# Mending node rows in SBUF by one-hot products, in place of a gather and a scatter of the running rows

**Profiler page.** The page is one execution under the profiler, slowest core; times in us unless marked ns, Lnnn a source line. Parts: engine busy times, 40 slices in busy tenths (PEclk is TensorE's granted clock), DMA queues, the critical chain, the costliest instruction groups (busy, mean ns, idle before and its releaser), DMA issues.

```text
span 7081.5 us, 128398 instructions
## 1 busy us (share of the span) xinstructions
PE 5857.1 (83%) x37821; PEld 3594.0 (51%) x37822; DVE 5481.0 (77%) x16478; ACT 1242.6 (18%) x2469; POOL 4720.9 (67%) x4568
## 2 busy tenths in 40 slices
PE   2784558669999399996999969997899969999498
PEld 2663224435555255553555535554555545555376
DVE  9888998889999788775887768776787767777534
ACT  0442444201111011111111111111111110101022
POOL 0887777167777567776777767776677767777500
PEclk9876789879999699997999979998899979999799
DMA  1221225323333233332333323333334333333332
GB/s 53 81 81 60 86 95 180 103 73 110 116 110 117 71 116 129 121 126 87 128 128 124 123 93 129 125 123 115 99 129 128 121 107 112 121 126 121 130 121 84
DMA packets 276619, 779.06 MB, mean 110 GB/s; under 512 B 107978, under 2 KB 156904, under 8 KB 231048
## 3 DMA queue, kind: packets, MB, share of 16 engines
q1 hardware_dynamic: 90824, 491.76, 18.1%
q0 software_dynamic: 145920, 249.73, 14.0%
q10 hardware_dynamic: 39744, 36.19, 2.0%
HBM read 409.09 MB, written 368.25 MB: 110 GB/s over the span
## 4 chain that ended last, share of the span: by engine, by line
POOL 28%; PE 27%; DVE 19%; issue 18%; DMA 6%; DVEq 2%; ACT 0%; POOLq 0%; SPq 0%
POOL edge_rows L649 26%; PE psum L817 17%; DMA edge_rows<-table,src_i 4%; PE psum L875 4%; DVE edge_rows L1531 4%; DVE hot_area L1481 3%; DVE hot_area L1425 2%; PE psum L866 2%; PE psum L881 2%; DVE hot_area L1428 2%; POOL R L649 2%; DVE region L1232 1%; DVE region L1161 1%; DVE edge_rows L1161 1%; DVEq L1420 1%
## 5 line engine op out<-in xcount | busy, mean ns | idle before, releaser
L817 PE MATMUL psum<-region,hot_area 128*128 128x384 bf16 (+1 forms) x27600 | 4559.2, 327 | 181.6 <-DVE hot_area L1481 125.7
L817 PEld LDWEIGHTS psum<-region,hot_area 128*128 128x128 bf16 x27600 | 2675.6, 97 | 2064.4 <-DVE hot_area L1481 183.6
L649 POOL DMA_INDIRECT edge_rows<-table,src_i x2990 | 2977.2, 996 | 1036.4 <-issue 907.1
L1481 DVE TENSOR_SCALAR hot_area<-ids_row,node_id 128x512 bf16<-128x512 int16 x6900 | 2335.1, 362 | 205.3 <-PE psum L817 197.5
L1531 DVE SCALAR_TENSOR_TENSOR edge_rows<-edge_rows,key 128x128 f32<-128x128 f32 x3680 | 1261.5, 343 | 538.7 <-DMA edge_rows<-table,src_i 533.0
L653 POOL DMA_INDIRECT payload_sorted<-sorted_sb,dst_i x782 | 868.3, 1110 | 403.8 <-issue 237.8
L1066 ACT ACTIVATE region<-psum 128x384 f32<-128x384 f32 (+1 forms) x1104 | 454.3, 499 | 2033.9 <-PE psum L817 2032.2
L649 POOL DMA_INDIRECT edge_rows<-wide_table,dst_i x598 | 688.1, 1151 | 182.2 <-issue 182.2
L855 PE MATMUL psum<-hot_area 128*128 128x400 bf16 x992 | 245.0, 403 | 229.3 <-DVE hot_area L1428 226.4
L1066 ACT ACT_TABLE_LOAD x110 | 141.1, 1283 | 1509.6 <-PE psum L817 1508.6
L1440 DVE TENSOR_TENSOR region<-region,psum 128x512 f32<-128x512 f32 (+1 forms) x336 | 205.7, 628 | 235.8 <-PE psum L875 233.7
(11 more groups left out here) (288 smaller groups left out, 3606.1 us busy)
## 6 DMA issues: line engine op xcount, KB each, us to landing
running_d<-edge_rows SPq DMA_DIRECT2D x230, 1088.0 KB
hot_area<-pair_counts SPq DMA_DIRECT2D x34, 1600.0 KB
running_s<-edge_rows SPq DMA_DIRECT2D x46, 1088.0 KB
edge_rows<-table,src_i POOLq DMA_INDIRECT x2990
ids_row<-fetched_ids_d ACTq DMA_DIRECT2D x230, 128.0 KB, 3.0
R<-pair_counts SPq DMA_DIRECT2D x16, 1600.0 KB, 6.7
H<-hi_rows SPq DMA_DIRECT2D x47, 544.0 KB
pair_counts<-R SPq DMA_DIRECT2D x13, 1600.0 KB
```

The lines of the kernel that those rows point to most:

```text
L649: pool.indirect_dma_start(out=out_, out_offset=None, in_=table_, in_offset=bass.IndirectOffsetOnAxis(ap=index, axis=0)).then_inc(done, 16)
L817: last = nc.tensor.matmul(fetched_ps[s][j][:, 0:PARTS * width], node_hot[g][:, b, j * P:(j + 1) * P], parts[:, t, :, 0:width], start=t == ...
L1481: made = v.tensor_scalar(node_hot[g][:, b, 0:KP[s] * P], ids_row[s][:], node_id[:, t:t + 1], None, ALU.is_equal)
```

**Timings so far.**

- median of 3 runs: 7080.9 us (7080.41 to 7087.52)
- the profiled execution: 7083.32 us, its span 7081.5 us
- busy share: PE, DVE, POOL, ACT: 83%, 77%, 67%, 18%
- mean granted TensorE clock: 0.92
- chain of waits: POOL, PE, DVE, issue, DMA: 28%, 27%, 19%, 18%, 6%

**Task.**

```python
# L1: sum over the edges of a node
msg = attention[:, :, None] * Wh[dst]
h_prime = jnp.zeros_like(Wh).at[src].add(msg)
# L2: five rounds, silu between them
h = jnp.einsum('nd,od->no', x, W) + b
m = jax.ops.segment_max(h[src], dst, num_segments=n_nodes)
x = jnp.where(jnp.isneginf(m), 0.0, m)
```

**Modification.** The gather of 128 running rows, their mending and the scatter are gone. The node rows are gathered as soon as the last running rows have been stored. One-hots (25 tiles of 128x128, made on VectorE once the scan is done) say which node takes which partition's joined state; TensorE multiplies them with the joined rows into three banks of PSUM, and VectorE adds the product to the gathered rows (attention), or takes their maximum tile by tile, with a term of -BIG for the nodes that need no mending (rounds). In the rounds this is done for three groups before the first product of the next table is read, and then for group g+3 after group g's product has been read and, in the first four, split.

```diff
-                pool.wait_ge(state_ready, pass_no + 1)
                 pool.wait_ge(scan_slot_free, (pass_no + 1) * CHUNKS + RING)
-                pool.sem_inc(gathering, 1)
-                gather(fix_rows[:], running[order], fix_row[order][:], fix_read)
-                pool.wait_ge(fix_made, pass_no + 1)
-                pool.sem_inc(gathering, 1)
-                scatter(running[order], fix_row[order][:], fix_rows[:], fix_written)
-                pool.wait_ge(fix_written, (pass_no + 1) * 16)
                 pool.sem_inc(gathering, 1)
                 for g, (a, m) in enumerate(TILE_GROUPS):
                     for t in range(a, a + m):
                         gather(R[:, t, :], running[order], last_row[order][:, t:t + 1], nodes_read[g])
...
+            def spread_fixes(pass_no, groups):
+                for g in groups:
+                    a, m = TILE_GROUPS[g]
+                    pe.wait_ge(joined_copied, pass_no + 1)
+                    pe.wait_ge(fix_hots_made, pass_no + 1)
+                    if g >= FIX_RING:
+                        pe.wait_ge(nodes_fixed, pass_no * NTG + g - FIX_RING + 1)
+                    for j in range(m):
+                        last = nc.tensor.matmul(fix_ps[g % FIX_RING][:, j, :], fix_hot[:, a + j, :], joined,
+                                                start=True, stop=True)
+                    last.then_inc(fix_spread, 1)
...
-                        act.wait_ge(nodes_read[g], r * (16 * m) + 16 * m * (P_MAX + 1))
+                        act.wait_ge(nodes_fixed, r * NTG + P_MAX * NTG + g + 1)
                         nc.scalar.activation(R[:, a:a + m, :], R[:, a:a + m, :], ACT.Silu).then_inc(silu_made, 1)
...
+                if ahead:
+                    for g in range(FIX_RING):
+                        ahead(g)
                 for g in read_product(job, add):
                     dve.wait_ge(product_read, job * NTG + g + 1)
                     dve.sem_inc(table_ready, 1)
                     if g < early:
                         group_parts(g)
+                    if ahead and g + FIX_RING < NTG:
+                        ahead(g + FIX_RING)
                 for g in range(early, NTG):
                     group_parts(g)
...
+                for t in range(TILES):
+                    last = v.tensor_scalar(fix_hot[:, t, :], iota_nodes[:], fix_at[order][:, t:t + 1], None, ALU.is_equal)
+                last.then_inc(fix_hots_made, 1)
                 dve.wait_ge(state_T_made, pass_no + 1)
                 step(v.tensor_tensor_scan(joined_T[:, 1:], across[:], state_T_ps, neutral, reset, op))
                 dve.sem_inc(joined_T_made, 1)
                 dve.wait_ge(joined_made, pass_no + 1)
-                dve.wait_ge(fix_read, (pass_no + 1) * 16)
-                step(v.tensor_tensor(fix_rows[:], fix_rows[:], joined_ps, op))
-                dve.sem_inc(fix_made, 1)
+                step(v.tensor_copy(joined, joined_ps))
+                dve.sem_inc(joined_copied, 1)
                 if more:
                     first_hots(pass_no + 1)
...
+            def fix_group(pass_no, op, g):
+                a, m = TILE_GROUPS[g]
+                dve.wait_ge(nodes_read[g], 16 * m * (pass_no + 1))
+                dve.wait_ge(fix_spread, pass_no * NTG + g + 1)
+                got = fix_ps[g % FIX_RING]
+                if op == ALU.add:
+                    last = v.tensor_tensor(R[:, a:a + m, :], R[:, a:a + m, :], got[:, 0:m, :], ALU.add)
+                else:
+                    for j in range(m):
+                        last = v.scalar_tensor_tensor(out=R[:, a + j, :], in0=got[:, j, :], scalar=unfixed[:, a + j:a + j + 1],
+                                                      in1=R[:, a + j, :], op0=ALU.add, op1=ALU.max)
+                last.then_inc(nodes_fixed, 1)
```

More of the change, by code:

```diff
@@ L55 @@
 ZERO_ROW = PAD_EDGES
-SPARE = PAD_EDGES + 1
-SCAN_ROWS = SPARE + P
+SCAN_ROWS = ZERO_ROW + 1
+FIX_RING = 3
 WIDE = D + HEADS
@@ L244, in build @@
         take = carver(edge_rows[:])
+        fix_hot = take([TILES, P])
+        take = carver(edge_rows[:])
         cells_T = [take([TILES * P]) for u in range(2)]
@@ L297, in build @@
         end_of_first = [sb("end_of_first_s", [P, 1]), sb("end_of_first_d", [P, 1])]
-        fix_row = [sb("fix_row_s", [P, 1], I32), sb("fix_row_d", [P, 1], I32)]
+        fix_at = [sb("fix_at_s", [P, TILES]), sb("fix_at_d", [P, TILES])]
+        unfixed = sb("unfixed", [P, TILES])
+        node_part = [sb("node_part_first", [P, TILES], I32), sb("node_part_last", [P, TILES], I32)]
         unbroken = [sb("unbroken_s", [P, P]), sb("unbroken_d", [P, P])]
@@ L304, in build @@
         diag = sb("diag", [P, P])
+        iota_nodes = diag
         state = sb("state", [P, D])
         joined_T = sb("joined_T", [P, P + 1])
-        fix_rows = sb("fix_rows", [P, D])
+        joined = iota_i[:].bitcast(F32)
         logit = sb("logit", [P, K, HEADS])
@@ L336, in build @@
         joined_ps = bank[4][:, 0:P]
+        fix_ps = [bank[5 + r][:, :].rearrange("p (j d) -> p j d", j=GROUP) for r in range(FIX_RING)]
         unbroken_ps = bank[4][:, 0:P]
@@ L425, in build @@
         joined_made = sem("joined_made")
-        fix_read = sem("fix_read")
-        fix_made = sem("fix_made")
-        fix_written = sem("fix_written")
+        joined_copied = sem("joined_copied")
+        fix_hots_made = sem("fix_hots_made")
+        fix_spread = sem("fix_spread")
+        nodes_fixed = sem("nodes_fixed")
         nodes_read = [sem(f"nodes_read{g}") for g in range(NTG)]
@@ L502, in _ @@
                 sp.dma_start(r[ZERO_ROW:ZERO_ROW + 1, :], terms[0:1, 0:D // HEADS, :].rearrange("p s h -> p (s h)"))\
-                    .then_inc(zeros_stored, 16)
-                sp.dma_start(r[SPARE:SCAN_ROWS, :], terms[:, 0:D // HEADS, :].rearrange("p s h -> p (s h)"))\
                     .then_inc(zeros_stored, 16)
@@ L635, in _ @@
             sp.wait_ge(out_stored, 16 * NTG)
-            sp.wait_ge(zeros_stored, 16 * 5)
+            sp.wait_ge(zeros_stored, 16 * 3)
             sp.wait_ge(table_stored, 16 * NTG * (ROUNDS + 2))
@@ L692, in read_nodes @@
                         gather(R[:, t, :], running[order], last_row[order][:, t:t + 1], nodes_read[g])
-            pool.wait_ge(zeros_stored, 16 * 5)
+            pool.wait_ge(zeros_stored, 16 * 3)
             read_first_ends(0)
@@ L911, in product_of_sums, with product @@
                     last.then_inc(product_made, 1)
-            def product(job, t_job, tiles, weight, ready):
+            def product(job, t_job, tiles, weight, ready, before=lambda g: None):
                 def transposes(g):
                     a, m = TILE_GROUPS[g]
+                    before(g)
                     ready(g)
@@ L964, in _ @@
             join(P_ATT)
+            spread_fixes(P_ATT, range(NTG))
             product(J_CONV, T_CONV, H, w_2[:, 0, :], inputs(3))
@@ L968, in _ @@
                 join(r + P_MAX)
+                spread_fixes(r + P_MAX, range(FIX_RING))
                 product(r + J_CONV + 1, r + T_CONV + 1, R, w_2[:, bass.ds(r + 1, 1), :].rearrange("p a o -> p (a o)"),
-                        lambda g: pe.wait_ge(silu_made, r * NTG + g + 1))
+                        lambda g: pe.wait_ge(silu_made, r * NTG + g + 1),
+                        lambda g: spread_fixes(r + P_MAX, range(g + FIX_RING, min(g + FIX_RING + 1, NTG))))
             fetch(P_MAX + ROUNDS - 1, D)
             join(P_MAX + ROUNDS - 1)
+            spread_fixes(P_MAX + ROUNDS - 1, range(NTG))
             pe.wait_ge(table_ready, NTG * (ROUNDS + 2))
@@ L1324, in split_parts, with new_table @@
                 step(v.tensor_copy(part(2), rest))
-            def new_table(job, add, early):
+            def new_table(job, add, early, ahead=None):
                 def group_parts(g):
@@ L1352, in fixes @@
                 step(v.tensor_tensor(tmp_2[:], tmp_2[:], cont[order][:, 0:1], ALU.mult))
-                step(v.tensor_scalar(tmp_1[:], row[:], float(SPARE), None, ALU.add))
-                step(v.scalar_tensor_tensor(out=tmp_3[:], in0=end_of_first[order][:], scalar=-1.0,
-                                            in1=tmp_1[:], op0=ALU.add, op1=ALU.subtract))
+                step(v.tensor_copy(tmp_3[:], key0_i[order][:]))
+                step(v.tensor_scalar(tmp_3[:], tmp_3[:], 4.0 * PAD_NODES, None, ALU.add))
                 step(v.tensor_tensor(tmp_3[:], tmp_3[:], tmp_2[:], ALU.mult))
-                step(v.tensor_tensor(fix_row[order][:], tmp_3[:], tmp_1[:], ALU.add))
+                step(v.tensor_scalar(tmp_3[:], tmp_3[:], -4.0 * PAD_NODES, None, ALU.add))
+                step(v.tensor_scalar(fix_at[order][:], iota[:, 0:TILES], -1.0, tmp_3[:], ALU.mult, ALU.add))
+                if order:
+                    step(v.tensor_scalar(node_part[0][:], start[order][:], 1.0 / STEPS, -0.4994, ALU.mult, ALU.add))
+                    step(v.tensor_scalar(tmp_t[:], end[order][:], -1.0, None, ALU.add))
```

(22 more changed lines are left out.)

**After the run.** Change in run time: -0.44%.

The changed kernel takes 7055.02 us (median of 6 runs, 7051.65 to 7062.17) against 7085.25 us (6 runs, 7080.41 to 7096.68): a ratio of 0.9956, 95% interval 0.9944 to 0.9969. The profiled execution took 7055.03 us, its span is 7053.2 us, 28.3 us less than before.

The account below looks back on a forecast made before the run. The prediction took the chain of last stores, correction gather, mending, scatter and node gathers to bound each pass's end. Gains of 23 us (rounds), 3 (attention) and 5 (last pass), less 2 for set-up, gave 29 us less: 7052 us, between 7034 and 7071.

Parts of the forecast that it names:

- The main cause: End of each pass: without the correction's gather, mending and scatter, node rows come 9.0 us earlier, 13.5 in the last pass.
- The one-hots are hidden: VectorE ahead of the join: 25 new one-hots, estimated at 5 us, hidden because the third group lands near 3269.8.
- it replaces the gathers as the pacemaker: VectorE at a round's end: mending costs 1.5 us a group with 1.10 us free, so VectorE sets the pace.
- Reading the first product only after three mendings: At a round's end, before the next table's first product is read: costs about 2.7 us.
- The shorter waits before the last products: At a round's end, VectorE's waits before the last products: give 1.7 us back.
- the over-priced mending: VectorE's mending of gathered rows: four steps like the scan's, 1.5 us a group; four groups lose 0.5 us each.
- Four rounds: Ends of the four rounds: a gain of about 6 us each, 23 together.
- the attention pass: End of the attention pass: gains perhaps 3 us; its add is one step a group, but VectorE is busy.
- the set-up: Set-up before the passes: costs about 2 us.
- The last pass: End of the last pass: gains 5 us, as VectorE paces it too and gathers meet the pair counts' load.
- The way to the other side: VectorE's one-hots and mendings cost twice the assumption: rounds end near 2.7 us later, about 7096 us; chance of slower 0.06.

**Why the prediction was right, and where its steps were off.**

The prediction gave 7052 us (7034 to 7071) and the time is 7055.02 us. Its mechanism held, with one step wrong and several terms off, which partly cancel.

**The main cause held.** It said that the end of each pass ran through a chain of last store, gather of the crossing rows, mending, scatter, and only then the node gathers, so that without the first part the node rows come 9.0 us earlier. In the trace of the first round the first node gather leaves 4.49 us after the join of the partitions' end states begins (the first transposition behind the last scan), instead of 13.45. Two runs show that this wait is what pays: with a gather and a scatter of 128 rows put back in front of the node gathers the kernel took 7124.5 us, and with the same two transfers behind them, where nobody waits, 7051.86 us. With the mending left out altogether and VectorE's one-hots for the next pass held until the first group had landed, the stretch from the join to the next pass's first product fell from 59.23 to 50.24 us in the rounds, the whole 9.0 us. The mending in SBUF gives back 3.6 us of these (53.80 us in the changed kernel). Some of what goes away is not the round trip's own: in the kernel before, the first node gather itself took 1.59 to 1.63 us at the five ends at which VectorE makes one-hots for the next pass, and ended 0.83 us after them; the prediction had the 1.63 us before it and made nothing of it.

**The one-hots are hidden, as forecast.** The 25 one-hots that say which node takes which mending take 4.99 us (5 were estimated), and VectorE still waits 3.90 us for the third group's rows. The margin is small: made twice over, they cost 4.1 us a round, since the first product is ready only some 4 to 5 us after the second group is mended.

**The step that failed: "it replaces the gathers as the pacemaker".** That was said of VectorE. The prediction priced a mending at 1.5 us a group, from the scan's steps, of which each waits for the one before; with 1.10 us free in each group, VectorE would have fallen behind by 0.5 us in four groups (0.4 by its own two numbers). The four steps of a mending have no wait between them and start 0.26 us apart, where the scan's start 0.39 apart: 1.13 us a group. VectorE keeps up, and in the third round it still waits 6.2 us for gathered rows in all; the reads of the products then follow one another 5.1 us apart, close to the 5.0 us of four gathers, and lose 0.26 us in three steps.

**The terms.** Reading the first product only after three mendings was put at 2.7 us; in the third round it is 2.4 us (the read stands 22.55 us after the join's start, where 29.15 before less 9.0 would be 20.15). The shorter waits before the last products gave back 0.5 us there and not 1.7. That this and the over-priced mending cancel is luck: 1.7 less four times 0.5 was forecast for the two together, 0.5 less 0.26 was measured. Rounds three and four gained 6.8 and 6.7 us, the first two only 4.2 and 4.0. In those two VectorE waited some 2.46 us for the last products, against 1.55 in rounds three and four; in the first, one gather landed 4.19 us after its issue instead of some 2.6 and held VectorE for 1.49; and in the second the kernel before had been 1.7 us quicker than in its other rounds. Four rounds gained 21.7 us (23 forecast), the attention pass 2.3 (3), and the set-up cost 1.8 (2). The last pass gained 8.0 us and not 5: there VectorE does set the pace, at 4.98 us a group, and the mending that was over-priced by 0.4 us counts six times, some 2.2 of the 3.0. The sum, 32.0 less 1.8, is 30.2 us, against 29 forecast; that it comes so near is in part luck, as the last pass gained 3.0 us more than forecast, the rounds and the attention pass together 2.0 less.

**The way to the other side** that the prediction named, one-hots and mending steps at 0.4 and 0.7 us each and a kernel slower than before, didn't come: a one-hot took 0.2 us and a mending step 0.28.

**What to carry to other kernels.**

A gather, a small correction and a scatter ahead of a bulk read cost their full latency, here 9.0 us for a mending of 0.29 us; where the correction can be applied to the rows after the bulk read, by engines that stand idle beside the gathers, part of it stays as gain, here some 60% (5.4 us a round). Price a run of independent vector steps by their spacing without waits, not by a dependent scan's. And before one counts on a transfer that starts earlier, one looks at what the other engines do at that moment: an edit that takes a wait away can move a gather under a burst that holds it up, as it did when the mending was left out and the first gather took 5.08 us.

**What the runs showed of the hardware.**

An indirect gather or scatter that GpSimd issued while VectorE made a run of 25 one-hots (128x512, bf16 from int16) could be held until the run was over. Without the mending, the first node gather took 5.06 to 5.08 us instead of 0.94 in each of the four rounds and ended 0.8 us after the one-hots. With the round trip put back in front, a scatter took 5.38 to 5.58 us in four of the five ends that have such a run and ended 0.12 us after it. In the kernel before, the first node gather was held so for its last part, at all five ends (1.59 to 1.63 us, ended some 0.83 us after the one-hots). With the one-hots moved behind the first group it was 0.94 us again, and the rounds' ends went from a mean of 54.27 to 50.24 us. In the other order, gathers first, it is VectorE that pays: the same 25 one-hots take 7.6 to 8.1 us beside running gathers instead of 6.65, as for each gather one of them takes some 0.52 to 0.55 us instead of 0.35, while the gathers keep their 0.94.

The mending's one-hots (128x128, f32 from f32) held no gather: with these made twice over, 10.2 us in a row, the gathers issued under them took 0.94 to 1.04 us. Nor was every transfer under a run of the wide ones held. The kernel before had its scatters through in 1.00 us there, one of the scatters put back took 1.01 us, and in the changed kernel, where two gathers have been issued before the wide one-hots begin, the third is issued 1.04 us into them and takes 0.94. What decides between the two was not tried and stays open.

The Trainium skill, SBUF — State Buffer, section "Who interferes with whom", says that VectorE in a two-port mode, which tensor_scalar can enter, and GpSimd exclude one another on a shared pair of ports for a whole instruction, and that the order of issue decides which of them waits. The two orders above agree with that in direction: 5.08 us for the gather in one, 7.61 us for the one-hots in the other. The length of the wait does not agree: one wide one-hot took 0.35 us, and the held gather waited for some fifteen more of them, to the end of the run; and the scatters of 1.00 us were not held at all.
